# Sixteen-head attention: fp32r rows in four strips instead of gathered bf16 rows

**Profile.** The page is one execution under the profiler, slowest core; times in us unless marked ns, Lnnn a source line. Parts: engine busy times, 40 slices in busy tenths (PEclk is TensorE's granted clock), DMA queues, the critical chain, the costliest instruction groups (busy, mean ns, idle before and its releaser), DMA issues.

```text
span 1469.0 us, 22267 instructions
## 1 busy us (share of the span) xinstructions
PE 1186.4 (81%) x8320; PEld 720.3 (49%) x8352; DVE 982.0 (67%) x2431; ACT 778.3 (53%) x1672; POOL 328.6 (22%) x309
## 2 busy tenths in 40 slices
PE   2296879999999977778787788786677768988997
PEld 1022223223322235556565566566445457777996
DVE  8295878989988467788788888885455453422413
ACT  1034657767666745677666687763232235423432
POOL 9202000000000044444444544441222100000001
PEclk7568989999999989999999999997789889999999
DMA  2732003011000000000000000000300000000000
GB/s 69 130 91 82 23 22 66 1 35 32 2 1 2 1 1 1 8 2 1 1 1 1 2 30 2 1 2 0 90 22 8 0 1 0 1 1 1 15 1 15
DMA packets 27127, 28.14 MB, mean 19 GB/s; under 512 B 5986, under 2 KB 22156, under 8 KB 26636
## 3 DMA queue, kind: packets, MB, share of 16 engines
q1 hardware_dynamic: 27020, 26.73, 7.2%
HBM read 22.33 MB, written 4.19 MB: 18 GB/s over the span
## 4 chain that ended last, share of the span: by engine, by line
PE 44%; DVE 38%; ACT 6%; issue 5%; SPq 3%; DMA 2%; POOL 1%; POOLq 0%; DVEq 0%; ACTq 0%
PE bank L1116 8%; PE bank L200 7%; DVE a_mx L346 6%; PE bank L230 5%; PE bank L242 5%; DVE b_mx L923 3%; DVE b_t L826 2%; PE bank L620 2%; DVE b_ss L830 2%; DVE b_r L871 2%; PE bank L1104 2%; PE bank L1106 2%; PE bank L1105 2%; ACT c_p L1234 2%; PE bank L1175 2%
## 5 line engine op out<-in xcount | busy, mean ns | idle before, releaser
L293 ACT ACTIVATE a_p<-bank 128x512 f32<-128x512 f32 x512 | 274.4, 600 | 220.8 <-PE bank L242 220.3
L346 DVE TENSOR_REDUCE a_mx<-bank 128x1 f32<-128x512 f32 x512 | 320.0, 680 | 86.3 <-PE bank L230 86.3
L230 PE MATMUL bank<-a_augk,a_augq 96*128 96x512 bf16 x512 | 208.1, 409 | 58.1 <-DMA a_augk<-a_scratch 48.8
L242 PE MATMUL bank<-a_augq,a_augk 99*128 99x512 bf16 x512 | 194.9, 388 | 19.4 <-DMA a_augq<-a_mpart 17.0
L230 PEld LDWEIGHTS bank<-a_augk,a_augq 96*128 96x128 bf16 x512 | 50.9, 99 | 229.3 <-DVE a_mx L346 145.9
L200 PE MATMUL bank<-a_p,a_v 128*32 128x512 f32 x1024 | 137.5, 609 | 0.0
L1221 ACT ACTIVATE d_h<-bank 128x512 f32<-128x512 f32 x128 | 74.1, 598 | 105.3 <-PE bank L1106 101.1
L1116 PE MATMUL bank<-d_pj,d_h 128*128 128x128 f32 x1024 | 120.7, 276 | 8.3 <-ACT d_h L1221 8.3
L1116 PEld LDWEIGHTS bank<-d_pj,d_h 128*128 128x128 f32 x1024 | 117.9, 192 | 12.1 <-ACT d_h L1221 10.8
L1384 DVE SCALAR_TENSOR_TENSOR x<-bank,d_w,x 128x128 f32<-128x128 f32 x128 | 36.0, 344 | 125.9 <-PE bank L1116 125.9
L980 POOL TENSOR_TENSOR b_r<-b_t 128x512 f32<-128x512 f32 x64 | 81.3, 1271 | 133.5 <-DVE b_t L828 133.5
(11 more groups left out here) (226 smaller groups left out, 2450.1 us busy)
## 6 DMA issues: line engine op xcount, KB each, us to landing
a_augq<-a_scratch SPq DMA_DIRECT2D x24, 192.0 KB
a_scratch<-a_parts SPq DMA_DIRECT2D x4, 768.0 KB, 3.3
a_augk<-a_scratch SPq DMA_DIRECT2D x24, 128.0 KB
b_rot<-in_c_rot SPq DMA_DIRECT2D x2, 1024.0 KB, 6.8
d_fc_in<-in_fc_w SPq DMA_DIRECT2D x8, 256.0 KB, 2.6
d_pj<-in_proj_w SPq DMA_DIRECT2D x8, 256.0 KB, 5.0
a_augk<-a_scratch SPq DMA_DIRECT2D x4, 384.0 KB
b_wqkv<-in_wqkv SPq DMA_DIRECT2D x2, 768.0 KB
```

The costliest lines, as they stand in the source:

```text
L230: mm(bank[m % 3][:, :], augq[au][0:PAD_ROWS, part, hu, qt * P:(qt + 1) * P], augk[au][0:PAD_ROWS, hu, half * BANK:(half + 1) * BANK], star ...
L242: mm(bank[3 + t % 3][:, :], augk[au][:, hu, kt * P:(kt + 1) * P], augq[au][:, half, hu, :], start=True, stop=True).then_inc(a_sT, 1)
L293: act.activation(probs[t % PROBS][:, :], bank[3 + t % 3][:, :], ACTF.Exp, scale=1.0 / float(DH0) ** 0.5).then_inc(a_exp, 1)
L346: vec.reduce_max(mx[u % 2][:, half, c:c + 1], bank[m % 3][:, :], AXX).then_inc(a_max, 1)
```

**Timings so far.**

| what | before |
|---|---|
| median time | 1471.66 us |
| profiled execution: time, span | 1470.78 us, 1469.0 us |
| PE, DVE, ACT busy over the span | 1186.4, 982.0, 778.3 us |
| 40 to 80 us: PE busy, granted clock, DMA share | 15.39 us, 0.50, 0.72 |
| 120 to 160 us: PE busy, granted clock | 30.40 us, 0.87 |
| 240 to 320 us: PE, DVE, ACT busy, granted clock | 77.08, 71.29, 55.94 us, 1.00 |
| 480 to 520 us: PE, DVE, ACT busy | 36.33, 12.76, 32.17 us |
| 520 to 560 us: PE, POOL busy | 28.34, 21.85 us |
| DVE, PSUM 128x128 to SBUF (line 389); 128x512 (line 327) | 273 ns; 690 ns |
| ACT copy of 128x512 (line 301) | 579 ns |
| fp32r 128x512 matmuls, starts of neighbours in the last block (lines 1104 to 1106) | 230 ns apart |
| bf16 matmuls of lines 230 and 242, starts of neighbours | 215 to 220 ns apart |

**Task.**

```python
n, s, d = x.shape                     # 2, 1024, 128; H = 16 heads of DH = 8
scale = 1.0 / np.sqrt(DH).astype(np.float32)
q = (x @ Wq).reshape(n, s, H, DH)
k = (x @ Wk).reshape(n, s, H, DH)
v = (x @ Wv).reshape(n, s, H, DH)
attn = jnp.einsum('nqhd,nkhd->nqkh', q, k) * scale
attn = jax.nn.softmax(attn, axis=-2)
z = jnp.einsum('nqkh,nkhd->nqhd', attn, v).reshape(n, s, d)
z = jnp.einsum('nqd,de->nqe', z, Wout)
return x + z
```

**Change tried.** The first block is rewritten; the rest only has its seams changed.

- The weights of q and k are padded on the host, so that one fp32 matmul gives the rows of four heads, each in a strip of 32 partitions with each of its 8 dimensions three times. ScalarE writes a rounded fp32r copy times a sign per row, VectorE adds the unrounded values times 0 or 1. A strip has 24 rows, and two more hold ones against the negated maximum in two parts. There is no DRAM scratch and no gather.
- Products contract over 24 (maxima) or 26 (transposed) rows of one strip, in fp32r. There are as many of them as before, each of 512 columns.
- VectorE takes the maximum of a 128x1024 tile over two banks in one instruction, 256 in place of 512.
- The maxima reach the query rows through TensorE: a matmul with the identity copies the rows to PSUM and four more add the maxima; ScalarE copies the sum to SBUF.
- A slot is: both halves of a tile of maxima (same strip), then two transposed tiles 19 slots later, then other turns. The products with the values come every other slot.
- The values' memsets go from POOL to VectorE, the output projection of both batches is done inside the first block, and the second block has three more waits on TensorE.

```diff
-SPLIT = 3
-QK_ROWS = SPLIT * SPLIT * DH0
-PAD_ROWS = -(-QK_ROWS // STRIP) * STRIP
-AUG = PAD_ROWS + SPLIT
-LEAD = 44
+QK_ROWS = 3 * DH0
+AUG = QK_ROWS + 2
...
+        PER = GH * QT
+        SLOTS = len(UNITS) * PER
+        LEAD, PVLAG, BEGIN = PER + 3, 3, -2
+        END = SLOTS + LEAD + 22
+        TURN = (0, 1, 2, 3)
...
+        for m in range(SLOTS):
+            at(later, m, "max", m)
+            for t in (2 * m, 2 * m + 1):
+                at(soon, m + LEAD, "s", t)
...
+            def open_soon(use):
+                k = sturn[use]
+                if k >= 3:
+                    pe.wait_ge(a_act, k - 2)
...
+                return bank[4 + k % 3]
+
+            def open_later(use):
+                k = lturn[use]
+                if k >= 2:
+                    pe.wait_ge(a_dve, k - 1)
+                return bank[2 * (k % 2)], bank[2 * (k % 2) + 1]
...
+            def score(t):
+                u, r = divmod(t, 2 * PER)
+                b, g, half = UNITS[u]
+                kt, hh = divmod(r, GH)
+                strip = slice(hh * STRIP, hh * STRIP + AUG)
+                out = open_soon(("s", t))
+                pe.wait_ge(a_act, sturn["shift", u] + 1)
+                mm(out, rows[1][u // 2 % 3][strip, kt * P:(kt + 1) * P], shifted[u % 2][strip, :], start=True,
+                   stop=True).then_inc(a_soon, 1)
...
+                    qt, hh = r // GH, TURN[r % GH]
+                    strip = slice(hh * STRIP, hh * STRIP + QK_ROWS)
+                    out = open_later(("max", m))
+                    pe.wait_ge(a_qk, 4 * G + 3 + half)
+                    for i in range(HALVES):
+                        q0 = half * BANK + qt * P
+                        done = mm(out[i], rows[0][G % 3][strip, q0:q0 + P],
+                                  rows[1][G % 3][strip, i * BANK:(i + 1) * BANK], start=True, stop=True)
+                        if i:
+                            done.then_inc(a_later, 1)
+                for use in pieces:
+                    score(use[1])
...
+                        mm(out, identr[:, :], rows[0][G % 3][:, half * BANK:(half + 1) * BANK], start=True, stop=False)
+                        pe.wait_ge(a_neg, u + 1)
                         for q in range(QT):
+                            done = mm(out[:, q * P:(q + 1) * P], nmax[u % 2][:, q, :, :].rearrange("p h c -> p (h c)"),
+                                      identr[:, :], start=False, stop=(q == QT - 1))
+                        done.then_inc(a_soon, 1)
...
+                        vec.reduce_max(mx[u % 2][:, qt, hh:hh + 1],
+                                       psum[:, 2 * (k % 2):2 * (k % 2) + 2, :].rearrange("p a k -> p (a k)"),
+                                       AXX).then_inc(a_dve, 1)
...
                 pe.wait_ge(b_pTd, max(n - 2, 0))
+                pe.wait_ge(b_rotq, n)
+                pe.wait_ge(b_kTc, max(n - 1, 0))
...
+                pe.wait_ge(b_rotk, n)
...
                     pe.wait_ge(b_res, max(r - 3, 0))
+                    pe.wait_ge(b_vc, r)
                     transpose_x(r, b_xT)
```

More of the change, by code:

```diff
@@ L83, in program @@
         vec, act, gps, sync = nc.vector, nc.scalar, nc.gpsimd, nc.sync
-        bank = [ctx.enter_context(nc.psum_tensor(f"bank{i}", [P, BANK], F32)) for i in range(8)]
+        psum = ctx.enter_context(nc.psum_tensor("psum", [P, 8, BANK], F32))
+        bank = [psum[:, i, :] for i in range(8)]
         ident = sb("ident", [P, P])
@@ L123, in rb @@
             return region.enter_context(nc.sbuf_tensor(name, shape, dt))
[L125 to L130, removed]
+        HALVES, QT = SEQ // BANK, BANK // P
+        identr = rb("a_identr", [P, P], F32R)
@@ L131, in program @@
+        wqk = rb("a_wqk", [P, 2, NG, P])
+        aug = rb("a_aug", [P, 2, 3])
+        xT = [rb(f"a_xT{b}", [P, SEQ]) for b in range(NB)]
+        near = [rb(f"a_near{i}", [P, BANK], F32R) for i in range(2)]
+        rows = [[rb(f"a_rows{j}{i}", [P, SEQ], F32R) for i in range(3)] for j in range(2)]
+        shifted = [rb(f"a_shifted{i}", [P, BANK], F32R) for i in range(2)]
         vaug = [rb(f"a_v{b}", [P, TPB, H0, STRIP]) for b in range(NB)]
-        PROBS = 9
+        PROBS = 12
         probs = [rb(f"a_p{i}", [P, BANK]) for i in range(PROBS)]
@@ L134, in program @@
         oT = rb("a_oT", [P, BANK])
[L135 to L138, removed]
+        mx = [rb(f"a_mx{i}", [P, QT, GH]) for i in range(2)]
+        nmax = [rb(f"a_nmax{i}", [P, QT, GH, STRIP], F32R) for i in range(2)]
         rden = rb("a_rden", [P, QT, GH])
-        scratch = [nc.dram_tensor(f"a_scratch{j}", [NB, P, SPLIT, SEQ], BF16).ap() for j in range(2)]
+        zT = [rb(f"a_zT{i}", [P, BANK]) for i in range(2)]
@@ L160, in program @@
[L160 to L170, removed]
@@ L171, in program, with at @@
-        ld_x = [sem(f"ld_x{b}") for b in range(NB)]
+        PER = GH * QT
[3 more added lines that the diff above has]
+        TURN = (0, 1, 2, 3)
+        soon, later = {}, {}
+        def at(table, slot, *use):
+            table.setdefault(slot, []).append(use)
+        for m in range(SLOTS):
+            at(later, m, "max", m)
+            for t in (2 * m, 2 * m + 1):
+                at(soon, m + LEAD, "s", t)
+        for G in range(NB * NG):
+            for i in range(4):
+                at(soon, PER * HALVES * (G - 1) + 4 + 7 * i if G else -1 + i // 3, "qk", G, i)
@@ new lines, in program @@
+        for u in range(len(UNITS)):
+            at(soon, PER * (u + 1) + 1, "shift", u)
+            at(later, PER * (u + 1) + LEAD + 5, "z", u)
+        for i in range(2):
+            at(soon, -2, "x", 0, i)
+            at(soon, 3 + 3 * i, "v", 0, i)
+            at(soon, 66 + 8 * i, "x", 1, i)
+            at(soon, 84 + 8 * i, "v", 1, i)
+            for b in range(NB):
+                over = PER * NG * HALVES * (b + 1) + LEAD + 8
+                at(soon, over + (3 - b) * i, "zT", b, i)
+                at(later, over + 2 + (3 - b) * i, "zo", b, i)
@@ L172, in program @@
+        SOON = [use for slot in range(BEGIN, END) for use in soon.get(slot, ())]
+        LATER = [use for slot in range(BEGIN, END) for use in later.get(slot, ())]
+        sturn = {use: k for k, use in enumerate(SOON)}
+        lturn = {use: k for k, use in enumerate(LATER)}
+        A_OVER = len(LATER)
+        ld_ident, ld_w0, ld_wqk, ld_const = sem("ld_ident"), sem("ld_w0"), sem("ld_wqk"), sem("ld_const")
+        ld_x = [sem(f"ld_x{i}") for i in range(2 * NB)]
         ld_layer = [sem(f"ld_layer{l}") for l in range(DEPTH)]
@@ L181, in program @@
[L181 to L187, removed]
-        def tensor_a(pe):
-            def output(G):
-                u, kt = divmod(G, TPB)
+        a_soon, a_later, a_pv = sem("a_soon"), sem("a_later"), sem("a_pv")
@@ L193, in output @@
                 b, g, half = UNITS[u]
[L194 to L197, removed]
+                pe.wait_ge(a_oT, u)
+                pe.wait_ge(a_act, sturn["v", b, kt // 4] + 1)
                 for hh in range(GH):
-                    pe.wait_ge(a_exp, GH * G + hh + 1)
-                    mm(bank[6][hh * STRIP:(hh + 1) * STRIP, :], vaug[b][:, kt, g * GH + hh, :],
-                       probs[(GH * G + hh) % PROBS][:, :], start=(kt == 0), stop=(kt == TPB - 1)).then_inc(a_pv, 1)
@@ L203, in tensor_a @@
-            pe.wait_ge(ld_ident, 16)
[L204 to L222, removed]
-                    u, r = divmod(m, PER)
[L224 to L256, removed]
-                        for q in range(QT):
-                            done = tr(bank[7][:, q * P:(q + 1) * P], oT[:, q * P:(q + 1) * P], ident[:, :])
-                        done.then_inc(a_full, 1)
@@ new lines, in values @@
+                    t = GH * c + hh
+                    pe.wait_ge(a_act, sturn["s", t] + 1)
+                    mm(bank[7][hh * STRIP:(hh + 1) * STRIP, :], vaug[b][:, kt, g * GH + hh, :], probs[t % PROBS][:, :],
+                       start=(kt == 0), stop=(kt == TPB - 1)).then_inc(a_pv, 1)
+            def score(t):
[7 more added lines that the diff above has]
+                   stop=True).then_inc(a_soon, 1)
@@ new lines, in tensor_a @@
+            pe.wait_ge(ld_ident, 16)
+            for slot in range(BEGIN, END):
+                values_at = soon.get(slot, ())
+                pieces = [use for use in values_at if use[0] == "s"]
+                m = slot
+                if 0 <= m < SLOTS:
+                    u, r = divmod(m, PER)
+                    G, half = divmod(u, HALVES)
+                    qt, hh = r // GH, TURN[r % GH]
[10 more added lines that the diff above has]
+                    score(use[1])
+                for use in values_at:
+                    kind = use[0]
+                    if kind == "x":
+                        b, i = use[1:]
+                        out = open_soon(use)
+                        pe.wait_ge(ld_x[2 * b + i], 16)
+                        for a in range(4):
+                            done = tr(out[:, a * P:(a + 1) * P], x[:, b * TPB + 4 * i + a, :], ident[:, :])
```

(188 more changed lines are left out.)

293 lines of the change are left out of this document (44 added, 249 removed).

**Predicted.** VectorE was to bound the first block: 20 us start + 350 steady + 21 last slots + 8 projections = about 399 us against 518, a 119 us gain, so 1352 us in all, 8 times in 10 between 1325 and 1410.

**Outcome.** The edit cost 12.5% of the run time.

The changed kernel takes 1654.42 us (median of 4 runs, 1649.82 to 1660.7) against 1471.59 us (4 runs) for the kernel before: ratio 1.1247, 95% interval 1.1202 to 1.1293. It is 183 us slower, where 1352 us was forecast. The profiled execution took 1649.82 us, its span is 1647.7 us.

A forecast was written before the change was run, and what follows sets the result against it.

The forecast's parts named there:

- Without the gather the first maximum: Start of the first block: first maximum near 20 us in place of 65, saving about 45 us.
- Products on different strips: TensorE, first block: different row strips overlap, about three at once; neighbours differ for half the pairs, giving 19 to 21 us a unit.
- VectorE was put at 1.15 us: First block, steady part: one 1024-column maximum per slot, 1.15 us each; VectorE's unit of 16 slots 20.9 us.
- The step that failed: TensorE, first block: overlapping strips bring a unit to about 19 to 21 us, so VectorE bounds.
- The serial terms: TensorE's work per first-block unit without overlap: 64 x 0.23 + 8 x 1.06 + 2.5 us.
- the way to a slower kernel: First block: no strip overlap and clock near 0.74, 411 us becoming 555, 1560 us in all; slower given 0.04.
- 1.37 forecast: First block: time per slot, 350/256 = 1.37 us.
- The prediction's serial sum for TensorE: First block: 25.7 us a unit if products run serially, no better than the 25.6 of before.
- the times of TensorE's groups before: First block before the change, 200 to 440 us: PE groups said to add up to almost the whole stretch.
- The rivals: Follow-up theories for the first block's low clock, not in the prediction: fp32r type, or TensorE's short waits; no chance given.
- The second block's new waits: Second block: added waits on TensorE, taken to cost nothing.

**Why the prediction was wrong.**

The main cause: products that contract over 24 or 26 of the 128 rows, 592 of the 1346 on TensorE between 200 and 600 us, hold TensorE's granted clock near its lower level, 1.2 GHz, for most of the first block (0.58 on the mean, where 1.00 is 2.4 GHz), although the engine is busy for 91% of that time. Everything on TensorE then takes up to nearly twice as long, the products with the values, which the change left alone, among it: 993 ns in place of 608. It is shown by kernels that differ from the changed one in the rows of these products. With the same products, in number, type, columns and order, over 128 rows, the clock is 1.00 and the kernel takes 1449.2 us; over 64 rows, 1569 us at a clock of 0.80; over 24 and 26 rows, always the same strip, 1748 us (0.51, traced in a longer run of 1807 us); and over the four strips of the change, 1654 us at 0.58. The low clock comes with the rows, not with the side by side running of strips, as the one-strip kernel shows, nor with waits, as TensorE is busy for 97 to 100% of the time there.

- Without the gather the first maximum was to come near 20 us and save about 45 us: right. It came at 14 us in place of 65.
- Products on different strips were to run at the same time: right. Confined to one strip the kernel takes 1748 us, 93 us more than with four. The Trainium skill ("TensorEngine Tiling (Array Packing)", Theoretical Speedup) gives up to 4x for contractions of 32 rows or less. The gain here is far from it: the order puts two products of one strip in a row, and eight products were seen to start in 2.66 us, 0.33 us each, against 0.43 us each in the one-strip kernel at the same level of the clock.
- VectorE was put at 1.15 us for a 1024-column maximum: nearly right, 1.22 us. It was not the bound: VectorE waited 191 of 400 us for TensorE, and even at full clock 4.5 of 15 us.
- The step that failed: TensorE's work for a unit (16 slots of one 1024-column maximum each) was put at 19 to 21 us, all at full clock, as in the steady part of this block before, so that VectorE would be the bound. It took 43 us (2.70 us a slot between 200 and 600 us), and TensorE was the bound. The serial terms were read from products with 96 to 128 rows filled, and the clock they were measured at did not carry over. A slot took 2.76 us at a clock of 0.50 and 1.56 to 1.67 us at 1.00 (9 maxima in 14 us and in 15 us), against 1.37 forecast. A low clock did stand in the prediction as the way to a slower kernel, 1560 us, but tied to two conditions, strips that do not overlap and a clock of 0.74. The strips overlapped, and the clock was lower.
- The size at full clock was off too. The prediction's serial sum for TensorE, 25.7 us a unit without any sharing, is 29.8 us in the kernel with full-height products (1.86 us a slot at a clock of 1.00). With sharing, the two short stretches at full clock give 25 to 27 us, not 19 to 21, so even at full clock TensorE rather than VectorE would probably have been the bound. With 256 slots of 1.56 to 1.67 us, the 14 us of the start, 30 to 35 us for the last slots without maxima (34.5 us with full-height products) and 935 us for the rest, I estimate 1380 to 1410 us at full clock, 30 to 55 us above the forecast. The low clock then cost some 245 to 275 us (estimate), more than the whole loss.
- A reading: the times of TensorE's groups before, 115, 114 and 81 us, do not add up to the stretch of 240 us but to 310, since neighbours overlap. That TensorE was busy for nearly all of it is right (77.08 of 80 us).
- The rivals as main causes fell. The fp32r type: the full-height products are fp32r too, and run at full clock. But in the strips the type has a share: with bf16 there the kernel takes 1543 us at a clock of 0.68. TensorE's short waits: with VectorE's reduction cut to half, the clock is still only 0.62, though the time falls to 1571 us. One more product of 128 rows in each slot leaves the time at 1643 us, no more than without, as the clock rises from 0.58 to 0.70. That supports the cause in sign, but the rise is smaller than was expected of it, and nearly all of it lies behind 460 us.
- The second block's new waits were taken as nothing: nothing contradicts it, but it is not shown. From its start to the end it is 934.7 us against 945.9 us before, and it also lost the output projection of one batch to the first block. (The first block before ends at 523 us by the second block's memset, where the prediction took 518.)

What stays open: what it is in few rows that the chip responds to (the rows that are filled, the part of the array that a product is given, or the data in it; no variant separates them), why bf16 lifts the clock, and why the same loop sits at the lower level for a stretch and at the full one for another.

**What to carry to other kernels.**

Before a product is cut to fewer rows of the array, count on its clock as well as on its duration: here prices read at a granted clock of 1.00 with 96 to 128 rows filled did not hold for 24 to 64. A shortened contraction that leaves the array mostly empty can cost more than it saves, even where strips do run side by side; the full-height product, of the same columns, was 205 us faster here. Look at the granted clock of the stretch first when products that were not touched became slower.

**What was unexpected of the hardware.**

- A TensorE that is busy for 97 to 100% of each 80 us can have a granted clock of 0.50 to 0.54, when some 4 in 10 of its products contract over 24 and 26 rows.
- More work can be free: 248 added 512-column products of full height left the time at 1643 us against 1654, as the clock rose.
- With 64 rows the same loop ran at a clock of 0.52 for one 80 us and at 1.00 for another, 24 maxima against 43.
- The type matters to the clock: bf16 in the same strips gave 0.68 over the first block in place of 0.58.
